# Reordering the five engines of a pipelined local-attention step

## The diff under test

All lists of engine operations of the step are in a new order. In TensorE's list the masks stand by themselves, the scores are two blocks of 64 matmuls, the second of them followed at once by the first 32 of the values; the later 96 follow the second half of the feed-forward, and the turn of x comes after these values and before the turns of q. The gate moves to bank 7, the linear half and the normed tile's turn to bank 6. The swapped half of the rotation is one operation with a step of -32 over the halves, where there were two. Loads of the next layer's weights and the splits of them come one step later. VectorE splits the input in two pieces of program.

```diff
-        gate_ps = bank[6][:, 0:3 * P].rearrange("p (c t) -> p c t", t=P)
+        fn_ps = bank[6][:, 3 * P:4 * P]
+        lin_ps = bank[6][:, 0:3 * P].rearrange("p (c t) -> p c t", t=P)
-        fn_ps = bank[7][:, P:2 * P]
-        lin_ps = bank[7][:, 0:3 * P].rearrange("p (c t) -> p c t", t=P)
+        gate_ps = bank[7][:, 0:3 * P].rearrange("p (c t) -> p c t", t=P)
@@ rotate
-            for a in range(2):
-                half = tab[:, b, n + 1, t, a * (DH // 2):(a + 1) * (DH // 2)]
-                i = eng.tensor_tensor(v4[:, :, a, :], s4[:, :, 1 - a, :],
-                                      half.unsqueeze(1).to_broadcast([P, m, DH // 2]), ALU.mult)
+            swapped = bass.AP(tensor=s4.tensor, offset=s4[:, :, 1:2, :].offset, ap=[s4.ap[0], s4.ap[1], [-(DH // 2), 2], [1, DH // 2]])
+            i = eng.tensor_tensor(dst[:, 1, :].rearrange("p (h a d) -> p h a d", a=2, d=DH // 2), swapped,
+                                  tab[:, b, n + 1, t, :].rearrange("p (a d) -> p a d", a=2).unsqueeze(1).to_broadcast([P, m, 2, DH // 2]),
+                                  ALU.mult)
```

More of the change, by code:

```diff
@@ L719, in _ @@
                         shift_rows(x1, s - 3, x1_shifted)
[L720 to L726, removed]
+                    if tile(s - 1) and layer(s - 1) + 1 < DEPTH and (s - 1) % NT <= 2:
+                        if (s - 1) % NT == 0:
+                            load_scales(sp, layer(s - 1) + 1)
+                        load_third(sp, layer(s - 1) + 1, (s - 1) % NT)
+                    if tile(s - 5) and (s - 5) % NT == NT - 1 and layer(s - 5) + 2 < DEPTH:
+                        wait_tile(sp, f_added, s - 5)
+                        load_rest(sp, layer(s - 5) + 2)
                     if tile(s):
                         place_values(s)
-                    if tile(s - 5) and s - 5 >= LAST:
-                        store(s - 5 - LAST)
+                    if tile(s - 6) and s - 6 >= LAST:
+                        store(s - 6 - LAST)
                 sp.wait_ge(out_stored, NT * 16)
@@ L754, in _ @@
                 for s in STEPS:
-                    if tile(s - 1):
-                        rotate_k(s - 1)
                     if tile(s - 4):
@@ L760, in _ @@
                         inverse_norms(s - 1, 0)
-                    if tile(s) and layer(s) + 1 < DEPTH and s % NT >= 2:
-                        low_part(pool, layer(s) + 1, s % NT - 2)
                     if tile(s):
                         inverse_norms(s, 1)
+                    if tile(s - 1) and layer(s - 1) + 1 < DEPTH and (s - 1) % NT >= 2:
+                        low_part(pool, layer(s - 1) + 1, (s - 1) % NT - 2)
+                    if tile(s):
+                        rotate_k(s)
                     if tile(s - 5) and s - 5 >= LAST:
@@ L840, in _ @@
                 for s in STEPS:
+                    if tile(s):
+                        copy_k(s, 0)
+                    if tile(s - 2):
+                        read_probs(s - 2, 1)
+                    if tile(s - 1):
+                        read_k(s - 1, 0)
+                    if tile(s):
+                        copy_k(s, 1)
+                    if tile(s - 4):
+                        affine(s - 4)
+                        gelu(s - 4)
                     if tile(s - 1):
                         read_k(s - 1, 1)
[L843 to L846, removed]
+                    if tile(s - 1) and layer(s - 1) + 1 < DEPTH and 1 <= (s - 1) % NT <= 3:
+                        high_part(act, layer(s - 1) + 1, (s - 1) % NT - 1)
                     if tile(s):
@@ L852, in _ @@
                     if tile(s):
+                        read_q(s, 1)
                         read_q(s, 0)
                         copy_v(s, 0)
-                        read_q(s, 1)
+                        copy_v(s, 1)
                     if tile(s - 1):
                         read_probs(s - 1, 0)
[L858 to L868, removed]
             @block.vector
@@ L882, in rotate_q @@
                     wait_tile(dve, (q_done[0], q_squared[1])[h], g)
+                    if h == 0 and g % NT == 0:
+                        dve.wait_ge(tab_ready, layer(g) + 1)
                     wait_tile(dve, tq_done[h], g - 1)
@@ L955, in add_ffn @@
                     nc.vector.tensor_tensor(x_rows[:, e % NT, :], x1_rows[:, e % NT, :], ffn_ps, ALU.add).then_inc(f_added, 1)
+                SHIFTED = (slice(DH, P), slice(1, P + 1)), (slice(0, DH), slice(0, P))
                 def split_input(n):
@@ L960, in split_input, with split_low @@
                         wait_tile(dve, v_done[h], n - 2)
-                    own, before = (slice(DH, P), slice(1, P + 1)), (slice(0, DH), slice(0, P))
-                    for rows, cols in (own, before):
+                    for rows, cols in SHIFTED:
                         i = nc.vector.tensor_copy(xs_hi[rows, n % 2, :].bitcast(F32R), xs_ps[rows, cols])
                     i.then_inc(xs_high, 1)
+                def split_low(n):
                     wait_tile(dve, xs_high, n)
-                    for rows, cols in (own, before):
+                    for rows, cols in SHIFTED:
                         i = nc.vector.tensor_tensor(xs_lo[rows, n % 2, :].bitcast(F32R), xs_ps[rows, cols], xs_hi[rows, n % 2, :],
@@ L980, in final_norm, with scale_tables @@
                                             ALU.subtract, ALU.mult).then_inc(z_norm, 1)
+                def scale_tables(t):
+                    first = 2 * (t % NT - 2)
+                    if first == 0:
+                        dve.wait_ge(qk_loaded, 16 * (layer(t) + 2))
+                    for c in range(2):
+                        i = scale_table(nc.vector, layer(t) + 1, first + c)
+                    if first:
+                        i.then_inc(tab_ready, 1)
                 for s in STEPS:
@@ L984, in _ @@
                         final_norm(s - 6 - LAST)
-                    if tile(s - 3):
-                        normalise_values(s - 3, 1)
-                        normalise_values(s - 3, 0)
+                    if tile(s - 5):
+                        gate_values(s - 5)
+                    if tile(s - 2):
+                        maxima(s - 2)
+                        offsets(s - 2)
+                    if tile(s - 1):
+                        scale_k(s - 1)
+                        rotate_q(s - 1, 1)
+                    if tile(s - 4):
+                        add_attention(s - 4)
                     if tile(s - 5):
@@ L992, in _ @@
                     if tile(s - 3):
-                        read_values(s - 3, 1)
-                    if tile(s - 4):
-                        statistics(s - 4)
+                        normalise_values(s - 3, 1)
+                        normalise_values(s - 3, 0)
+                    if tile(s):
+                        split_input(s)
                     if tile(s - 1):
@@ L998, in _ @@
                     if tile(s):
-                        split_input(s)
+                        split_low(s)
+                    if tile(s - 1) and layer(s - 1) + 1 < DEPTH and 2 <= (s - 1) % NT <= 3:
+                        scale_tables(s - 1)
+                    if tile(s - 4):
+                        statistics(s - 4)
+                    if tile(s - 3):
+                        read_values(s - 3, 1)
                     if tile(s - 4):
                         normalise(s - 4)
[L1002 to L1008, removed]
                     if tile(s - 2):
@@ L1012, in _ @@
                         squared_norms(s, 1)
-                        if s % NT == 0:
-                            dve.wait_ge(tab_ready, layer(s) + 1)
                         rotate_q(s, 0)
@@ L1017, in _ @@
                         read_values(s - 3, 0)
[L1018 to L1027, removed]
             @block.tensor
@@ L1047, in turn_q @@
                     wait_tile(pe, q_rotated[h], g)
-                    wait_last(pe, ((o_ready[0], to_read[1])[h], g - 2), (tk_read[h], g - 1))
+                    wait_last(pe, (o_ready[h], g - 2), (tk_read[h], g - 1))
                     turn(h, [[rot_q[:, a, cols(i)] for a in range(2)] for i in pairs_of(h)], tq_done[h])
@@ L1052, in turn_probs @@
                     wait_tile(pe, exp_ready, a)
-                    wait_last(pe, (tq_read[h], a + 1), ((o_ready[0], to_read[1])[h], a - 1))
+                    if h == 0:
+                        wait_last(pe, (tq_read[0], a + 1), (o_ready[0], a - 1))
+                    else:
+                        wait_last(pe, (to_read[1], a - 1), (tq_read[1], a + 1))
                     turn(h, [[prob[:, 2 * i:2 * i + 2, :]] for i in pairs_of(h)], tp_done[h])
@@ L1059, in turn_k, with values @@
                     turn(h, [[rot_k[:, 0, cols(i)]] for i in pairs_of(h)], tk_done[h])
-                def values(a, part):
-                    if part == 0:
+                def values(a, first, end):
+                    if first == 0:
                         pe.wait_ge(v_placed[a % 2], v_moves(a))
```

(70 more changed lines are left out.)

1 line of the change is left out of this document (removed).

## What the kernel has to compute

```python
def attn_layer(x, Wqkv, qs, ksc, Wo):        # 16 heads of 64, windows of 32
    q, k, v = split(x @ Wqkv)
    q = l2norm(q) * qs
    k = l2norm(k) * ksc
    q = q * cos * scale + rotate_half(q) * sin * scale
    k = k * cos * inv + rotate_half(k) * sin * inv
    return local_attention(q, k, v) @ Wo     # softmax(8 q k + mask) v, own and previous window
def ffn_layer(x, g, bln, W1, b1, W2, b2):
    hg = (layernorm(x) * g + bln) @ W1 + b1
    a, gate = split(hg)
    return a * gelu(gate) @ W2 + b2
for i in range(6):
    x = attn_layer(shift_tokens(x), ...) + x
    x = ffn_layer(shift_tokens(x), ...) + x
```

## Where the time went without the edit

| what | before |
|---|---|
| median of 3 runs | 662.87 us (661.05 to 663.3) |
| the profiled execution | 662.15 us |
| its span, slowest core | 660.3 us (cores 656.0 to 660.3) |
| PE busy | 581.0 us, 88% |
| DVE busy | 526.7 us, 80% |
| ACT busy | 504.1 us, 76% |
| POOL busy | 486.4 us, 74% |

### Its profile

The page is one execution under the profiler, slowest core; times in us unless marked ns, Lnnn a source line. Parts: engine busy times, 40 slices in busy tenths (PEclk is TensorE's granted clock), DMA queues, the critical chain, the costliest instruction groups (busy, mean ns, idle before and its releaser), DMA issues.

```text
span 660.3 us, 26114 instructions; the slowest of 8 cores (656.0 to 660.3 us)
## 1 busy us (share of the span) xinstructions
PE 581.0 (88%) x10715; PEld 459.5 (70%) x10721; DVE 526.7 (80%) x1095; ACT 504.1 (76%) x1121; POOL 486.4 (74%) x309
## 2 busy tenths in 40 slices
PE   3226578899999999999999999999999999999873
PEld 1015356577888887777787888877776878887672
DVE  6987567988888888888888889888896888888533
ACT  2512258789899988999899999889996998888710
POOL 2665379887888887788987888877887777877201
PEclk9757777999999999999999999999998999999976
DMA  7300322421423342333523224243335122222200
GB/s 188 95 32 1 108 66 79 107 52 40 113 75 94 91 114 70 98 100 99 137 60 100 80 75 127 68 102 83 90 94 135 49 58 51 54 60 69 72 8 14
DMA packets 42020, 52.96 MB, mean 80 GB/s; under 512 B 11312, under 2 KB 23472, under 8 KB 41904
## 3 DMA queue, kind: packets, MB, share of 16 engines
q1 hardware_dynamic: 40656, 50.64, 28.8%
q10 hardware_dynamic: 1248, 0.66, 0.5%
HBM read 19.30 MB, written 0.33 MB: 30 GB/s over the span
## 4 chain that ended last, share of the span: by engine, by line
PE 73%; POOL 7%; DVE 3%; issue 3%; ACT 2%; DMA 1%; POOLq 0%; DVEq 0%; ACTq 0%
PE bank L1036 18%; PE bank L1093 18%; PE bank L1141 8%; PE bank L1153 8%; PE sim L1130 6%; PE bank L1071 6%; PE bank L1169 3%; POOL rn L738 2%; POOL rot_k L681 1%; POOL rot_k L677 1%; PE bank L1148 1%; POOL rot_k L748 1%; PE sim L1118 1%; PE bank L1178 1%; PE bank L1177 1%
## 5 line engine op out<-in xcount | busy, mean ns | idle before, releaser
L738 POOL TENSOR_TENSOR rn<-ss,neghalf 128x16 f32<-128x16 f32 x60 | 174.2, 2904 | 38.1 <-DVE ss L879 36.5
L836 ACT ACTIVATE prob<-sim,off,qsc 128x64 f32<-128x64 f32 x480 | 145.5, 442 | 1.0 <-DVE off L903 0.7
L677 POOL TENSOR_TENSOR rot_k<-k_tok,tab 128x1024 f32<-128x1024 f32 x30 | 71.1, 2371 | 54.0 <-DVE k_tok L889 54.0
L877 DVE TENSOR_REDUCE ss<-sq 128x16 f32<-128x1024 f32 x60 | 73.2, 1220 | 29.2 <-ACT sq L800 26.4
L1093 PE MATMUL bank<-w_hi,xs_hi 128*128 128x512 f32 x180 | 86.7, 482 | 8.4 <-DVE rot_q L681 4.6
L681 POOL TENSOR_TENSOR rot_k<-k_tok,tab 128x512 f32<-128x512 f32 x60 | 75.4, 1280 | 0.0
L1093 PE MATMUL bank<-w_hi,xs_lo 128*128 128x512 f32 x180 | 74.5, 414 | 0.0
L1093 PE MATMUL bank<-w_lo,xs_hi 128*128 128x512 f32 x180 | 73.0, 406 | 0.0
L748 POOL TENSOR_TENSOR rot_k<-rot_k 128x1024 f32<-128x1024 f32 x30 | 70.9, 2364 | 2.4
L1036 PE MATMUL bank<-turn_sb,rot_q 128*128 128x128 f32 x480 | 66.1, 284 | 0.7 <-DVE oT L924 0.6
L1141 PE MATMUL bank<-wo_sb,oT 128*128 128x128 f32 x480 | 62.2, 283 | 0.3 <-issue 0.3
(11 more groups left out here) (153 smaller groups left out, 1331.8 us busy)
## 6 DMA issues: line engine op xcount, KB each, us to landing
v_win<-v_tok SPq DMA_DIRECT2D x180, 128.0 KB, 2.8
w_whole<-wqkv SPq DMA_DIRECT2D x18, 512.0 KB, 4.5
v_win<-v_tok SPq DMA_DIRECT2D x108, 64.0 KB, 2.0
wo_sb<-wo SPq DMA_DIRECT2D x6, 512.0 KB, 5.6
w_sb<-w SPq DMA_DIRECT2D x6, 384.0 KB, 5.9
w_sb<-w2b SPq DMA_DIRECT2D x6, 192.0 KB, 5.8
x<-x SPq DMA_DIRECT2D x30, 31.8 KB
qk_sb<-qk_rows SPq DMA_DIRECT2D x6, 128.0 KB, 4.8
```

The lines of the kernel that those rows point to most:

```text
L677: eng.tensor_tensor(heads(dst[:, 0, :]), heads(src), tab[:, b, n, t, :].unsqueeze(1).to_broadcast([P, m, DH]), ALU.mult)
L738: nc.gpsimd.tensor_tensor(rn[:, w, :], ss[:, w, :], neghalf[:], ALU.pow).then_inc(rn_ready[w], 1)
L836: i = nc.scalar.activation(prob[:, h, :], sim[:, h % 2, (h // 2) * KEYS:(h // 2 + 1) * KEYS], ACT.Exp, bias=off[:, h:h + 1], scale=qsc[:, ...
L877: nc.vector.tensor_reduce(ss[:, w, :], heads(sq[:]), AX, ALU.add).then_inc(ss_ready[w], 1)
```

## A guess before measuring

The prediction took TensorE to bound the layers: three removed blocks at some 0.13 us save 0.39 us per step, 10 us over about 26 full steps, so 662.9 - 10 = 653 us, range 645 to 665.

## On the chip

Run time went up by 3.2%.

| what | before | after |
|---|---|---|
| median | 663.09 us (661.05 to 663.54) | 683.82 us (682.59 to 684.7) |
| ratio, 95% interval | | 1.0323 (1.0297 to 1.0349) |
| span of the profiled execution | 660.3 us (656.0 to 660.3) | 680.8 us (674.6 to 680.8) |
| PE busy, 187 to 562 us | 373.02 us | 346.96 us |

The change makes the kernel 3.2% slower. Most executions in which the cores of one die ran longer at a lower granted clock are left out of the ratios; the medians have them all. The page of the kernel after: busy time, and the chain that ended last.

What follows compares the result with a forecast made beforehand.

Steps and rivals of the forecast that it cites:

- TensorE bounds the layers: In the layers, TensorE is busy 373.02 of 375.00 us from 187 to 562 us; a 17.85 us step has no gap.
- Fewer changes between kinds of matmul: In TensorE's step, six separate blocks of small matmuls become three, each removed block worth some 0.13 us, 0.39 us per step.
- leaving a block: First projection matmul behind a block of small matmuls takes 0.34 us, the next 0.23, so leaving costs about 0.11 us.
- Entering, put at little: Going into a small-matmul block: 96 value matmuls take 0.37 us per 32, against 0.38 to 0.39 for a lone block.
- The new waits: Turn of x needs the feed-forward sum earlier; ScalarE's value readout stands behind exponentials; joins tight but mostly covered by TensorE.
- The strongest way to the other side: In three steps of five, exponentials start about 1 us late; TensorE loses 0.7 us net per step, 672 us; slower: 0.19.
- The swapped half in one operation: In the rotation, one operation saves DVE and POOL a few tenths of a us per step, off the path.

## Review

### Why the prediction was wrong

The prediction was 653 us, 10 us faster, with a range of 645 to 665; measured were 683.8 us, 20.7 us slower. **The main cause** is VectorE operations of a few tenths of a microsecond that stand still beside GpSimd's passes over 1024 columns of SBUF. In the changed kernel, between 187 and 562 us (slowest cores, 6 before and 7 after), the scaling of the query norms (128x16) took 859 ns in the mean instead of 164, and the two table products 1247 ns instead of 476, and TensorE waited behind them: its busy time there fell from 373.0 to 347.0 us. With the table products put elsewhere and GpSimd's low part of the weights (the subtraction of their rounded part, 1024 columns) replaced from layer 2 on by a power of the same length on 13 columns, all five kinds of step (by the place of the tile in its layer) took 17.1 to 17.2 us in the median, where the changed kernel has 17.1 to 20.2 and the kernel before 17.8 to 18.1, and the kernel took 658.8 us, ratio to before 0.990 (0.986 to 0.995).

Point by point:

- *TensorE bounds the layers, one step is 17.85 us and has no gap.* Right but for a pause of 0.16 us in the middle of the turns of q, in each of the 21 steps from 187 to 562 us, which a busy time with modelled ends doesn't show.
- *Fewer changes between kinds of matmul save 0.39 us per step: three blocks of small matmuls less at 0.13, nearly all of it for leaving a block.* Right in direction, too small, and read from the wrong pair. An undisturbed step fell from 17.84 to 17.12 us, 0.72 us. In the kernel before, the first projection matmul takes 0.34 us to the next start behind small ones, but 0.32 behind full-size ones of another kind too (medians of 21 steps), so leaving costs a projection 0.02 us and not 0.11. It costs a feed-forward matmul 0.10 (0.21 instead of 0.11). Entering, put at little, costs 0.09: the last feed-forward matmul ahead of small ones takes 0.21 us to the next start, 0.11 ahead of turns. That the two come to 0.11 to 0.19 us per block, near the forecast's 0.13, is luck. Nor were three blocks saved: the masks, which used to lead into the first scores, now stand alone between full-size matmuls, and the projection behind them takes 0.34 us to the next start as it did behind scores. And 0.16 us of the gain is the pause in the turns of q: in the new order they no longer wait for VectorE to read the turned values out of their bank. No run splits a block again, so how the rest divides is read from two traces only.
- *The new waits, of the turn of x and behind the exponentials, are tight but mostly covered by TensorE's own work.* This is the step that failed. The waits that came were mostly others, and not covered: TensorE waited 12.0 us ahead of turns and 9.4 us ahead of projections between 187 and 562 us. The lists were followed with the durations of the trace before, and a duration was taken as a property of the operation. In the new order VectorE's query scaling falls beside GpSimd's low part of the weights, and its table products beside the addition of the rotated keys. The scaling went from 0.16 us to 1.43 and ended 0.03 us after GpSimd's pass; the first of two table products went from 0.48 to 2.24. Moving the table products alone gave 672.6 us, moving the low part too 666.7, where it stops the clamp of the norms instead.
- *The strongest way to the other side: ScalarE's share of the weight split makes the exponentials late, 0.7 us per step, 672 us.* The sign, less than half of the size (9 us of 21), and not the mechanism. With the table products moved and the power in the low part's place, ScalarE's passes were all still there (12 in 187 to 562 us, 1.06 us each). They made the exponentials 0.35 us late and not 1, and no place had a median above 17.3 us.
- *The swapped half in one operation saves a few tenths, off the path.* As forecast: on VectorE 0.68 us instead of two of 0.41, on GpSimd 2.38 instead of two of 1.28.
- Not in the forecast at all: filling the pipeline. It takes 3 us longer, and with the moves up to 5. Medians of the cores, us (eight, in the last column the six at an even clock):

| stretch | before | changed | table products and low part moved | table products moved, power for the low part |
|---|---|---|---|---|
| first projection to first output projection | 59.0 | 62.2 | 63.9 | 61.8 |
| the first step after it | 18.7 | 21.1 | 17.7 | 20.5 |
| the other 28 steps | 487.1 | 501.7 | 487.4 | 475.9 |

So 14.5 us of the loss lie in the steps, another 2.4 in the first one, where on core 7 the clamp of the norms takes 2.3 us beside the addition of the rotated keys (17.7 us with both moved), and 3.2 in the filling. With both moved the 28 steps together are as long as before the change, and what keeps that kernel above it is the filling, 4.9 us more. Its cause is not shown. TensorE's granted clock is lower there: on core 3 it was 2.4 GHz throughout from 110 to 130 us before, and in the mean 0.96 and 0.87 of that in the two halves of the stretch after.

The Trainium skill, "SBUF — State Buffer", section "Who interferes with whom", has the rule: VectorE and GpSimd share a pair of ports, a VectorE instruction with two SBUF inputs or in a two-port mode contends with GpSimd, and whoever comes first "gets the shared pair for the whole instruction". The trace agrees for the wide passes: 1.43 us for a 0.16 us operation, until the 2.35 us pass of 1024 columns ended. It doesn't agree for GpSimd's power of 13 or 16 columns, which also reads and writes SBUF: beside 2.43 us of it the same operation took 0.17 us, and table products, with two SBUF inputs, took 0.47 to 0.51 us beside 2.9 us of it (825 of them in the kept traces). Whether the operation or the few columns make the difference is not shown.

The rest of the price of the low part is GpSimd's own time. Put directly behind the rotated keys, it stretches nothing on VectorE, but the normed tile comes later (it waits for GpSimd's passes over the rotated keys and the 2.34 us of the low part), and the kernel takes 680.2 us. Whether there is an order that keeps the short steps and has room for the low part was not found in these runs.

### What to carry to other kernels

When an order is changed, follow the lists with two durations for each VectorE operation of the kinds that stood still here, a product of two SBUF inputs or a plain scalar operation from SBUF to SBUF: its own, and the rest of the GpSimd pass that it may land beside. A small operation between a reduction and a scaling is the one to look at, since all that follows inherits its standstill. And compare the mean of an operation before and after: 164 against 859 ns for the same shape found the cause at once, where the busy share (80 to 82%) told nothing.

### What the runs showed of the hardware that was not expected

- GpSimd's power of 16 columns takes 2.91 us and doesn't stop VectorE's scalar operations; its plain addition or subtraction of 1024 columns takes 2.34 to 2.43 us and stops them to its end. In the changed kernel the normalisation of 128x128 took 0.35 us beside such a power:

```profile
316.36 2.91 POOL L737 TENSOR_TENSOR rn<-ss,neghalf 128x16 f32<-128x16 f32 x1
316.42 0.35 DVE L941 TENSOR_SCALAR fxn<-x,fmv,frs 128x128 f32<-128x128 f32 x1 [0.35 <-POOL frs L160]
```

- GpSimd's own passes kept their length: the wide ones took 2.34 to 2.43 us, with a VectorE operation stopped beside them or not. Whether a VectorE operation that runs already would hold up a pass is not shown, as hardly one stood so.
- VectorE's products that read their first input from PSUM (the rotation of q, 0.68 us) kept their length beside the wide passes in every run, and so did its reductions of 1024 columns (1.2 us).
- 64 small matmuls in one block take 0.79 us from start to next start, and 32 take 0.38 to 0.39, so the block itself gains nothing by its length. Its neighbours do: six matmuls of the feed-forward take 0.87 us between two blocks of small matmuls, 0.69 behind one and ahead of a projection, and 0.67 between turns of full size.
